# A two-stage graph network: part of the second stage's products moved into the first stage's groups

### Which function is being tuned?

```python
h = relu(layernorm(x))
# layer 0: attention with 4 heads, softmax over the edges of a destination
xp = (h @ W).reshape(n, H, F)
e = leaky_relu(a_s[src] + a_d[dst], 0.2)
e = exp(e - segment_max(e, dst)[dst])
alpha = e / segment_sum(e, dst)[dst]
x = x + relu(segment_sum(alpha * xp[src], dst) + bias)
# layer 1: sum of neighbours, then two dense layers
h = relu(layernorm(x))
edge_agg = segment_sum(edge_attr @ We + be, dst)
x_comb = concatenate([h, edge_agg])
neigh = segment_sum(x_comb[src], dst)
h = x_comb + neigh
x = x + relu(h @ W1 + b1) @ W2 + b2
```

### What does the change do?

The 49 blocks of y are parted into the first 19 ("early") and the other 30. During the first stage, each early block is loaded and split into its three parts in one of the group pairs with groups 4 to 41 (ScalarE and VectorE, `split_block`). In each of the 45 groups from 42 to 86, TensorE multiplies the finished adjacency rows of the group before with the 19 early blocks (`row_products`): three products behind each of the adjacency pairs 9 to 13 and four behind pair 14, all after the sums of V. VectorE reduces the three parts of the result (`keep_products`), as the last thing of the group's item, and SyncE stores it to `zpart`. One more set of 19 products stands behind the last group. In the second stage the windows 0 to 23 still multiply all 49 blocks; the 25 windows from 24 to 48 multiply 30, and load and add the rows of `zpart`. Only 30 blocks of y are split between the stages, in three chunks of ten. Some small tiles now share storage.

```diff
 assert (RT - 1) * 128 < NG * J <= CPAD <= GE and RT <= 16
 FARHI = 1 << 20
 assert NB < CW and OFF <= 256 and NB % 3 == 1 and NB * 128 <= NPAD and GE == J * 128
-YCH = ((0, 13), (13, 25), (25, 37), (37, 49))
-assert YCH[-1][1] == NB
+HB = 19
+EARLY = 2 * (HB + 2)
+WLATE = 24
+YCH = ((19, 29), (29, 39), (39, 49))
+assert YCH[0][0] == HB and YCH[-1][1] == NB and WLATE % 3 == 0 and EARLY == 42
...
+        zpart = dram("zpart", [NPAD, C])
...
-        yb = big[:, 0:NB * NK * C // 2].bitcast(BF16).rearrange("p (h c) -> p h c", c=NK * C)
-        Y0 = NB * NK * C // 2
+        yb = big[:, 0:(NB - HB) * NK * C // 2].bitcast(BF16).rearrange("p (h c) -> p h c", c=NK * C)
+        Y0 = (NB - HB) * NK * C // 2
...
+        ybl = tabb[:, YL0:YL0 + HB * NK * C // 2].bitcast(BF16).rearrange("p (h c) -> p h c", c=NK * C)
...
+        yst = hb[0][:, 0, :]
+        zps = hb[0][:, 1, :]
+        zq = hb[1][:, 0, :]
...
+        rpP = pc[:, 0:NK * C]
...
+        def staged(eng, body):
+
+            for it in range(2):
+                for b in range(2):
+                    body(it * 2 + b, b, it, "plain")
+            for lo, hi, stage in ((2, EARLY // 2, "split"), (EARLY // 2, NG // 2, "late")):
+                with eng.Fori(lo, hi) as it:
+                    for b in range(2):
+                        body(it * 2 + b, b, it, stage)
+            body(NG - 1, 0, NG // 2, "late")
...
+            def load_block(n, h):
+                row = sp.value_load(blocks[0:1, bass.DynSlice(h, 1)], min_val=0, max_val=N - 1)
+                sp.wait_ge(s("y_out"), n * 16 - 16)
+                sp.dma_start(yst, sums1[bass.DynSlice(row, 128), :]).then_inc(s("yl0"), 16)
+
+            def store_products(n):
+                head = sp.value_load(heads[0:1, bass.DynSlice(n - 2, 1)], min_val=0, max_val=N - 1)
+                after(sp, s("zp_f"), n, 1)
+                after_dma(sp, s("zp_out"), n)
+                sp.dma_start(zpart[bass.DynSlice(head, 128), :], zps).then_inc(s("zp_out"), 16)
...
+                if stage == "split" and b == 0:
+                    load_block(n, it - 2)
                 if not (isinstance(n, int) and n < 2):
                     store_projected(n - 2, base_of(n - 2))
...
                     store_adjacency(n - 1, 1 - b)
-
-            for b in range(2):
-                item(b, b, 0)
-            with sp.Fori(1, FULL) as it:
+                if stage == "late":
+                    store_products(n + 1)
...
+            store_products(NG + 1)
...
+            def load_products(w, rows=128):
+                sp.dma_start(zq[0:rows, :], zpart[bass.DynSlice(w * 128, rows), :]).then_inc(s("z_load"), 16)
+
+            sp.wait_ge(s("zp_out"), 16 * (NG + 2))
...
                     load_z(w + 1)
+                    if late or (static and w == WLATE - 1):
+                        load_products(w + 1, LASTW if static and w == NB - 2 else 128)
...
+            def split_block(h, k):
+                if k == 0:
+                    act.wait_ge(s("yl0"), h * 16 + 16)
+                    a(ybl[:, bass.DynSlice(h, 1), 0:C].rearrange("p a c -> p (a c)"), yst, ACT.Copy, "ys0")
+                else:
+                    act.wait_ge(s("ysr"), h + 1)
+                    a(ybl[:, bass.DynSlice(h, 1), C:2 * C].rearrange("p a c -> p (a c)"), yst, ACT.Copy, "ys1")
...
+                if stage == "split" and b == 1:
+                    split_block(it - 2, 0)
...
+                if stage == "split" and b == 1:
+                    split_block(it - 2, 1)
...
+            def row_products(n, b, lo=0, hi=HB):
+                if lo == 0:
+                    if isinstance(n, int) and n == NG + 1:
+                        pe.wait_ge(s("ab_ev"), (NG - 1) * J + NEND)
+                    else:
+                        pe.wait_ge(s("ab_ev"), n * J - J)
+                    pe.wait_ge(s("ys2"), HB)
+                    after(pe, s("zp_f"), n, 2)
+                for h in range(lo, hi):
+                    ins = nc.tensor.matmul(rpP, adjT[b][:, :, h], ybl[:, h, :], start=(h == 0), stop=(h == HB - 1))
+                if hi == HB:
+                    ins.then_inc(s("rp_b"), 1)
...
+                if stage == "late":
+                    for c in range(9, 15):
+                        adjacency(n, c, c + 1)
+                        row_products(n + 1, 1 - b, 3 * (c - 9), 3 * (c - 9) + 3 if c < 14 else HB)
+                elif not is_extra:
                     adjacency(n, 9, 15)
...
             project_window(NG - 1)
+            row_products(NG + 1, 0)
...
+                first_h = HB if late else 0
+                for h in range(first_h, NB):
                     if static_first and h in [lo for lo, _ in YCH]:
-                        after(pe, s("ys2"), [lo for lo, _ in YCH].index(h))
+                        pe.wait_ge(s("ys2"), HB + 1 + [lo for lo, _ in YCH].index(h))
                     if not static_first:
-                        if h == 16:
+                        if h == first_h + 13:
                             transpose_z(w - 1, (k - 1) % 3)
-                        if h == 32:
+                        if h == first_h + 25:
                             project_z(w - 1)
-                    ins = nc.tensor.matmul(pay[k][0:rows, 0:NK * C], adjT[k][:, 0:rows, h], yb[:, h, :],
-                                           start=(h == 0), stop=(h == NB - 1))
+                    part = ybl[:, h, :] if h < HB else yb[:, h - HB, :]
+                    ins = nc.tensor.matmul(pay[k][0:rows, 0:NK * C], adjT[k][:, 0:rows, h], part,
+                                           start=(h == first_h), stop=(h == NB - 1))
...
+            def split_block(h, k):
+                if k == 0:
+                    dve.wait_ge(s("ys0"), h + 1)
+                    v.tensor_tensor(yst, yst, ybl[:, bass.DynSlice(h, 1), 0:C].rearrange("p a c -> p (a c)"),
+                                    ALU.subtract).then_inc(s("ysr"), 1)
+                else:
+                    dve.wait_ge(s("ys1"), h + 1)
+                    v.tensor_tensor(ybl[:, bass.DynSlice(h, 1), 2 * C:3 * C].rearrange("p a c -> p (a c)"), yst,
+                                    ybl[:, bass.DynSlice(h, 1), C:2 * C].rearrange("p a c -> p (a c)"),
+                                    ALU.subtract).then_inc(s("ys2"), 1)
+
+            def keep_products(n):
+                after(dve, s("rp_b"), n, 1)
+                after_dma(dve, s("zp_out"), n)
+                v.tensor_reduce(zps, rpP.rearrange("p (k c) -> p c k", k=NK), AX.X, ALU.add).then_inc(s("zp_f"), 1)
...
+                if stage == "split" and b == 1:
+                    split_block(it - 2, 0)
...
+                if stage == "split" and b == 1:
+                    split_block(it - 2, 1)
                 if not is_extra:
                     edge_marks(n, 2)
                     if not (isinstance(n, int) and n == NG - 1):
                         edge_marks(n + 1, 0)
+                if stage == "late":
+                    keep_products(n + 1)
...
+            keep_products(NG + 1)
...
-                dve.wait_ge(s("z_load"), w * 16 + 16)
+                dve.wait_ge(s("z_load"), w * 32 + (32 - 16 * WLATE) if late else w * 16 + 16)
+                if late:
+                    v.tensor_tensor(state[0:rows, 0:C], state[0:rows, 0:C], zq[0:rows, :], ALU.add)\
+                        .then_inc(s("fin"), 1)
+                    dve.wait_ge(s("fin"), w + (NG * FIN - WLATE + 1))
```

More of the change, by code:

```diff
@@ L108, in gnn_kernel @@
         unit = sb("unit", [128, TW])
-        tabb = sb("tabb", [128, NT * ROW])
-        tab = tabb[:, :].rearrange("p (t c) -> p t c", c=ROW)
+        YL0 = J * KE // 2 + J * 64 + J * CW // 2
+        tabb = sb("tabb", [128, YL0 + HB * NK * C // 2])
+        tab = tabb[:, 0:NT * ROW].rearrange("p (t c) -> p t c", c=ROW)
         SELW = J * WIN
@@ L135, in gnn_kernel @@
         ohl = tabb[:, LO0:LO0 + J * 64].bitcast(BF16).rearrange("p (j k) -> p j k", k=128)
-        yb = big[:, 0:NB * NK * C // 2].bitcast(BF16).rearrange("p (h c) -> p h c", c=NK * C)
-        Y0 = NB * NK * C // 2
+        yb = big[:, 0:(NB - HB) * NK * C // 2].bitcast(BF16).rearrange("p (h c) -> p h c", c=NK * C)
+        Y0 = (NB - HB) * NK * C // 2
         CA0 = LO0 + J * 64
         ohc = tabb[:, CA0:CA0 + J * CW // 2].bitcast(BF16).rearrange("p (j k) -> p j k", k=CW)
[L140 to L143, removed]
+        assert YL0 == CA0 + J * CW // 2 and YL0 >= ADW and Y0 + (NB - HB) * C <= BIGW
+        assert YL0 + HB * NK * C // 2 >= NT * ROW
+        ybl = tabb[:, YL0:YL0 + HB * NK * C // 2].bitcast(BF16).rearrange("p (h c) -> p h c", c=NK * C)
+        yf = [big[:, Y0 + (lo - HB) * C:Y0 + (hi - HB) * C].rearrange("p (h c) -> p h c", c=C) for lo, hi in YCH]
         allsum = big[:, 0:NT * ST].rearrange("p (t c) -> p t c", c=ST)
@@ L253, in gnn_kernel @@
         nu = sb("nu", [128, 2 * H])
-        fxw = sb("fxw", [128, C])
+        fxw = pick[1]
         frd = sb("frd", [128, H])
-        fo = sb("fo", [128, C])
-        fx = sb("fx", [128, C])
```

(142 more changed lines are left out.)

8 lines of the change are left out of this document (4 added, 4 removed).

### Where does the old version spend its time?

How to read it: one execution, slowest core, us unless ns; L and a number is a source line. 1 busy time by engine, 2 the same in 40 slices (tenths; PEclk the granted TensorE clock), 3 DMA queues, 4 the chain that set the end, 5 groups by cost and what they waited for, 6 DMA issues and landing times.

```text
span 3056.2 us, 63790 instructions
## 1 busy us (share of the span) xinstructions
PE 2191.8 (72%) x16208; PEld 1743.0 (57%) x16208; DVE 1825.9 (60%) x6198; ACT 1073.2 (35%) x2295; POOL 1709.8 (56%) x1626
## 2 busy tenths in 40 slices
PE   4476766776666776766776766776766766699998
PEld 3354555555554554554554555555554555588887
DVE  7576666676676666666666676666666666411111
ACT  3144434344334434343433443443443344200000
POOL 4566666666666666666666666666666665000000
PEclk8676777777777767777877777777777777899999
DMA  9855655655555655655555555555555555666564
GB/s 192 136 164 184 197 156 190 196 163 183 187 167 189 190 164 189 192 171 181 192 162 190 180 174 190 182 171 190 174 180 189 173 179 169 233 223 220 213 214 147
DMA packets 276907, 560.29 MB, mean 183 GB/s; under 512 B 113395, under 2 KB 211139, under 8 KB 248081
## 3 DMA queue, kind: packets, MB, share of 16 engines
q1 hardware_dynamic: 226763, 444.37, 42.4%
q0 software_dynamic: 50112, 115.56, 16.6%
HBM read 382.53 MB, written 177.22 MB: 183 GB/s over the span
## 4 chain that ended last, share of the span: by engine, by line
PE 36%; issue 21%; DVE 13%; POOL 8%; another core or an unknown queue 8%; ACT 6%; ACTq 4%; DMA 3%; DVEq 1%; SPq 0%; POOLq 0%
PE pv L1244 9%; POOL big L812 8%; PE pv L1129 7%; PE pv L1190 6%; ACT xsb L848 4%; PE pt L1244 4%; ACTq L901 3%; DMA big<-table,idx 2%; PE pt L1119 2%; PE pa L1173 1%; ACT big L848 1%; PE pm L1157 1%; DVE tabb L1473 1%; PE pa L1119 1%
## 5 line engine op out<-in xcount | busy, mean ns | idle before, releaser
L812 POOL DMA_INDIRECT big<-table,idx x1566 | 1676.5, 1071 | 848.7 <-issue 398.4
L848 ACT ACTIVATE xsb<-pt 128x343 f32 x1042 | 476.6, 457 | 994.3 <-remote 391.9
L1129 PE MATMUL pv<-big 128*128 128x128 f32 x3132 | 540.9, 344 | 75.3 <-ACT big L848 50.6
L1190 PE MATMUL pv<-big 128*128 128x133 f32 x3132 | 482.0, 293 | 135.8 <-issue 131.7
L1129 PEld LDWEIGHTS pv<-big 128*128 128x128 f32 x3132 | 506.4, 253 | 115.4 <-issue 69.3
L1190 PEld LDWEIGHTS pv<-big 128*128 128x128 f32 x3132 | 411.1, 196 | 192.0 <-issue 181.3
L1119 PE MATMUL pt<-tabb 128*128 128x343 bf16 x1042 | 420.1, 403 | 64.1 <-ACT xsb L848 31.4
L1473 DVE TENSOR_TENSOR tabb<-iotah,keyp 128x2064 bf16<-128x2064 bf16 x261 | 320.1, 1227 | 0.0
L1244 PE MATMUL pv<-big,xsb 128*128 128x384 bf16 (+1 forms) x1617 | 279.0, 329 | 18.5 <-DVE big L1775 18.5
L848 ACT ACTIVATE xsb<-pa 128x343 f32 x521 | 238.4, 458 | 147.4 <-ACT xsb L848 49.3
L1244 PEld LDWEIGHTS pv<-big,xsb 128*128 128x128 bf16 (+1 forms) x1617 | 230.3, 146 | 52.2 <-issue 21.2
(11 more groups left out here) (289 smaller groups left out, 2877.8 us busy)
## 6 DMA issues: line engine op xcount, KB each, us to landing
adj<-xsb SPq DMA_DIRECT2D x87, 1568.0 KB
big<-in_edge_attr_dram SPq DMA_DIRECT2D x87, 1152.0 KB
xsb<-adj SPq DMA_DIRECT2D x33, 1568.0 KB, 6.1
selb<-rel SPq DMA_DIRECT2D x87, 576.0 KB
tabb<-adj SPq DMA_DIRECT2D x16, 1568.0 KB, 6.1
big<-table,idx POOLq DMA_INDIRECT x1566
state<-sums SPq DMA_DIRECT2D x87, 130.5 KB
sums<-state SPq DMA_DIRECT2D x87, 130.5 KB
```

What stands on the lines that cost most here:

```text
L812: pool.indirect_dma_start(out=V[b][:, j, 0:rows], out_offset=None, in_=table, in_offset=bass.IndirectOffsetOnAxis(ap=index[b][:, j:j + 1], ...
L848: return nc.scalar.activation(out_, in_, func, **kw).then_inc(s(name), 1)
L1129: ins = nc.tensor.matmul(sumA[b], SEL[b][:, j, :], AT[b][:, j, :], start=(j == 0), stop=(j == J - 1))
L1190: ins = nc.tensor.matmul(sumV[b], SEL[b][:, j, :], V[b][:, j, 0:TAB], start=(j == 0), stop=(j == J - 1))
```

### What were the times without the change?

| | us |
|---|---|
| median of 3 runs | 3062.15 (3060.74 to 3067.22) |
| the profiled execution, its own time | 3058.14 |
| its span in the trace | 3056.2 |
| PE busy | 2191.8 (72%) |
| DVE busy | 1825.9 (60%) |
| POOL busy | 1709.8 (56%) |
| ACT busy | 1073.2 (35%) |
| mean granted TensorE clock | 0.770 of full speed |

### What was predicted before the run?

The prediction took TensorE to bound the second stage and a chain across engines to set the first stage's groups. Its terms summed as 3062 - 62 - 4 + 135 + 5 = 3136 us, range 3070 to 3190 us.

### Did it help?

Slower: a run takes 2.0% more time than it did.

The changed kernel takes 3122.22 us (median of 10 runs, 3107.83 to 3143.58) against 3064.67 us (10 runs of the kernel before, 3058.4 to 3067.22): a ratio of 1.0198, 95% interval 1.0173 to 1.0223. It is slower by about 61 us. The profiled execution has a span of 3129.9 us, 73.7 us over the one before; the runs after the change spread more than those before, and this one lies above their median.

What follows compares the result with a forecast made beforehand.

Steps and rivals of the forecast that it cites:

- The second stage: 25 late windows with 30 products: 5.8 us each, between TensorE's 5.1 us and nearby DMA time, saving 62 us.
- The smaller split between the stages: Between the two stages, splitting fewer blocks of y saves about 4 us more, the author's estimate.
- The first stage, the mechanism: At a late group's end, VectorE takes the reduction in order after the products, before the next group's first copies.
- The first stage, the sizes: After V, pairs and products take 4.2 us; tails 2.6 us later, taken as 3.0 us a group, 135 us over 45.
- The early blocks: Splitting the early blocks during the first stage adds some 5 us.
- The sum: Whole kernel: 3062 - 62 - 4 + 135 + 5 = 3136 us, slower; chance of slower 0.83.
- The other side: Delay after V largely absorbed by the gather or a steady clock: 1 us a group, about 3046 us; faster 0.13.

### Why was the prediction right in its sum, and where its steps missed?

The main cause of the slower time is the 19 products and their reduction in each of the 45 late groups of the first stage (42 to 86). They stand in a chain across engines that sets the length of a group. With no products, reduction and store at all (so that the 19 early blocks miss from the sums of the 25 late windows), and the rest of the change kept, the kernel took 3005.96 us, 0.9796 of the kernel before; with them it takes 1.0198 of it. So they cost 123 us, and the rest of the change brings 63 us. Below, V stands for the sums of the weighted rows on TensorE, and the tails scan is the first step of the next group for which VectorE needs an answer of TensorE and ScalarE.

- **The second stage.** The prediction put the 25 late windows, which multiply 30 blocks instead of 49, at 5.8 us each: TensorE's 5.1 us, raised since the DMA time of the window is near it. It put the gain at 62 us. Measured: 5.83 us and 63.7 us. The size held; the reason held in part. From 2980 to 3110 us TensorE is busy 120.94 of 130 us, so 5.4 us of a window are TensorE's own, and the remaining 0.4 us are waits for VectorE, which adds the loaded partial sums. The DMA engines are busy for 0.90 of this time, so the two do nearly meet. The smaller split between the stages was put at 4 us; the stretch around it and the end of the kernel together gave 4.4 us.
- **The first stage, the mechanism.** The prediction said that VectorE, in order, would stand at the reduction until the products are done, and only then begin the next group. The trace shows it: 10.0 us of idle time ahead of each reduction, and next to none ahead of the logits, the next group's first step on gathered rows, where there were 3.41 us. But this is not all of the cost. With the reduction moved one group later, behind the tails scan, 51 us of the 123 us came back and 72 us stayed. There VectorE starts on the logits early and then waits for TensorE and ScalarE, since the next group's first transpose and ScalarE's evictions stand behind the products; the tails scan came 7.3 us after V, for 4.8 us before. Of these 2.5 us some 1.0 us is late completions on TensorE, which ScalarE waited for in 16 of 42 groups, and the prediction had nothing for them. By the profiled executions the split is the other way, 1.8 us of a group's 3.0 us came back. So the waiting at the reduction is about half of the cost, and the products' place on TensorE is the other half.
- **The first stage, the sizes.** The step that was mis-sized is the time from the end of V to the reduction. The prediction took 4.2 us at full clock for the pairs and products in between, and raised the whole delay of a group from 2.6 to 3.0 us for the lower clock. Measured is 7.2 us from V to the start of the reduction: 5.0 us until the last product ends by its record, and 2.25 us more until its semaphore let VectorE go. The tails scan therefore came 5.3 us later than before, not 2.6 to 3.0 us.
- **What the prediction left out.** Part of the delay is given back in the same group: 1.9 us between the tails scan and the reading of the peak sums, where VectorE had been idle for 1.41 us ahead of the peak sums and now is hardly idle (0.01 us), and 0.5 us between the lookups and the end of V. 5.3 - 2.4 = 2.9 us by these means, and 3.0 us by the starts of the groups, as forecast: two errors that cancel, so that the right size of this term was luck. Over the 44 groups that the profile spans this is 132 us.
- **The early blocks.** Their splits and what else changed up to group 42 took 8.6 us, forecast 5 us. One execution does not settle this term: in the profiles of the four experiments, whose code is the same up to group 42, the stretch is 13.7, 15.4, 15.7 and 22.1 us longer than in the kernel before. The 5 us were too few.
- **The sum.** Forecast 3136 us; measured 3122.22 us, inside the range of 3070 to 3190 us. The profiled execution, at 3129.9 us, is closer to the forecast than the median, since the changed kernel's runs spread over 36 us.
- **The other side.** The prediction named as the way to a faster time that the delay is absorbed, at 1 us a group. With one product behind each pair, six for 19, the kernel took 0.9915 of the kernel before, with groups 0.8 us longer than in the kernel before. So the sign depends on how many products stand in the chain: at six, the delay is small enough. But that kernel leaves 13 of the 19 blocks out of its sums while its second stage omits all 19; a second stage that multiplies these 13 again would give back part of the gain, and no run measured that.

The place that looked free was not. With the same products behind the peak sums, where TensorE has some 3 us without work, the reduction waited almost never, and the kernel took 1.0012 of the kernel before, no difference that can be told from zero. A group was still 1.5 us longer, 1.3 us of it between the peak sums and the lookups: the products took longer there (a mean record of 440 ns, where it was 365 ns behind V) and reached over the gap.

### What carries over to other kernels?

Idle time of an engine inside a chain that crosses engines is not free room: work put there delays whatever stands behind it on the same engine, and the evictions and copies of others. When work moves from a stage that one engine bounds to a stage that a chain bounds, price it by how much later the next link starts, then look for idle time later in the period that gives some of it back. A consumer that runs in order, such as the reduction here, belongs where its input has long been ready; that alone brought 51 of 123 us.

### What did the runs show of the hardware?

The semaphore of the last product came later than the record of the product says. In the first 43 of the 46 sets of products of the changed kernel, the reduction began 0.5 to 4.1 us after the modelled end of the last product, 2.3 us in the mean. In the last three sets, when the gathers are over, it began 0.24, 0.04 and 0.04 us after it. The granted clock in the records was at 1.00 while the last products of the set that ends at 1805.69 ran, and the reduction began 2.06 us after them. With six products in place of 19, the gap over the same 43 sets was 1.2 us in the mean, 0.7 us in the median.

It is not peculiar to the products. In the kernel before, an adjacency pair that stands ahead of the sums of V is taken up by ScalarE like this:

```profile
1832.60 0.19 PE L1121 MATMUL pt<-tabb 128*128 128x49 bf16 x1
...
1837.97 0.46 ACT L848 ACTIVATE xsb<-pt 128x343 f32 x1 [1.93 <-remote]
```

The pair's record ends at 1832.79, and the eviction begins 5.2 us later, after 1.93 us of idle time on ScalarE; over groups 43 to 84 the mean distance is 4.2 us. The Trainium skill, page "Perfetto Trace Analysis", section "Tensor Engine Instruction (MATMUL, LD_WEIGHTS)", says that the profiler computes a matmul's reported end from the instruction's size and an SBUF delay, so that it is a model and no measurement; these gaps agree with that. What held the completions back was not tried in a run and stays open. For a reader of such traces it means: where an engine idles for a matmul, the start of the waiting instruction tells better than the end of the matmul's bar when the matmul was done.
